# Another association of the per-image matrix, stores issued by ScalarE, a third chunk place, and another order in set-up and tail

## The chip, the cores and the metric

The kernel runs on one core of one Trainium2 chip. The metric is the device time of one execution in microseconds, as the median of several. TensorE (PE) multiplies matrices, VectorE (DVE), ScalarE (ACT) and GpSimd (POOL) work elementwise, and SyncE (SP) issues transfers. Each engine runs its own instructions in order and waits on semaphores.

## The reference

x is 8 images of 256 channels by 128 x 128 positions (n = 16384 tokens per image), float32. GroupNorm, linear attention, and a residual:

```python
y   = groupnorm(x, 32 groups)                       # per image
qkv = einsum('bchw,oc->bhwo', y, w_qkv) + b_qkv     # 16 heads of 16, q k v each
k   = layernorm16(k) * kln_w + kln_b                # std with ddof=1, eps added to the std
v   = layernorm16(v) * vln_w + vln_b
kv  = einsum('bnhd,bnhe->bhde', k, v) / n           # 16 x 16 per head and image
out = einsum('bnhd,bhde->bnhe', q, kv)
return x + out                                      # back in channel order
```

## The kernel before

**Work per image.** q is never formed. Since `out` is linear in y, each image has one 256 x 256 matrix M, and the output is M applied to y plus a shift. Two streams run at once on TensorE. For image b, every step of 256 tokens (64 steps per image, 512 in all) is projected to k and v in 15 columns per head (L907 to L910, fp16 split into high and low parts, so three matmuls per half and token tile). For the image before, `mix` (L934) multiplies 512 tokens of the normalised x, still held in a ring of 72 steps, with M (L943 to L945, three matmuls per half of the input channels), 69 steps later. After step 511 only mixes are left, 69 of them and a few held back.

**A step** runs through the engines so: TensorE projects; VectorE adds the bias (L728); ScalarE squares (L541); VectorE sums the squares (L736); ScalarE takes roots (L547); POOL adds epsilon and multiplies the two sigmas (L421, L425); VectorE inverts (L742); POOL scales V (L432); TensorE accumulates K by V in four 16 x 16 blocks per 32 x 32 matmul (L926), from step 72 on four steps at once, five steps behind. Besides, ScalarE normalises x (L526), casts it to fp16 (L535) and evacuates mixes from PSUM with scale and shift (L561); POOL makes the low part of the cast (L416). The places in each engine's program are a loop over steps, written by hand; the order of calls in it is the engine's order.

**The matrix.** From the accumulated sums S (block diagonal, `read_sums`, L744) come M and the shift: `multiply_u` (L955) makes U = S'G, with G = `g_mat`, 128 x 257 per group of eight heads; ScalarE copies U out of PSUM (`copy_u`, L565); `multiply_m` (L964) and `multiply_shift` (L973) make U'L, where L = `l_sc` is the layernorm matrix of v, block diagonal in 16 x 16 blocks and held 128 x 128, scaled for this image. That scaling takes per image a diagonal matrix (`spread_diagonals`, L711), a product with the mask that spreads it over rows (`spread_rows`, L949) and a product with L (`fold`, L717). VectorE adds the identity and splits M into fp16 parts (`add_diagonal`, `split_m`). The change is at step 1 to 4 of the next image, the scaling at steps 8 to 16.

**Statistics.** GroupNorm statistics of image b+1 are taken during image b from a second load of x in chunks of 128 x 512 (64 per image): VectorE's `bn_stats` at L676. The chunks have two places (`xs`, XSS = 2), and in image 0, when no output is stored yet, also the two output places (`o_sb`), PLACES = 4. `chunk_place` (L298) tells a chunk's place and which chunk was there before. The first image is loaded at once into the ring, 16 slots of two chunks per half, and its statistics are set-up: VectorE takes most, ScalarE 15 of the odd half's (BY_ACT) as sums and sums of squares.

**Queues.** All large transfers are on SP's queue, in the order of its loop: at each step the load of a unit of x (`load_unit`, L336, waits until POOL has freed the place), the chunks (`load_chunk`, L343, wait until VectorE has read the chunk two places back), then the store of this step's mix (`store`, L350, waits for the evacuation). An evacuation waits until the store before the last has landed (two output places; after image 7's first mix also the `xs` places).

**Set-up and tail.** Unread matmuls (`unread`, L979) run before step 0, started by counts of statistics. At step 511 ScalarE squares, evacuates one held mix, takes the roots, and evacuates the rest.

Of the kernel before, what the change touches and what calls it, by code (L numbers as in the profile page):

```python
# [5 lines left out]
B, C, H, W = 8, 256, 128, 128  # L6
N = H * W
HEADS, D = 16, 16
J = D - 1
P = 128  # L10
# [29 lines left out]
XSS = 2  # L40
# [11 lines left out]
BY_ACT = [(4, 1), (5, 1), (6, 1), (7, 1), (8, 0), (8, 1), (9, 0), (9, 1), (10, 0), (10, 1), (11, 0), (11, 1), (12, 1),  # L52
          (13, 0), (13, 1)]
# [22 lines left out]
def build(nc, x, w_qkv, b_qkv, kln_w, kln_b, vln_w, vln_b, consts, out):  # L76
# [9 lines left out]
    with ctx:  # L86
# [22 lines left out]
        l_mat = sb("l_mat", [P, 2, P], fp32)  # L109
        l_sc = sb("l_sc", [P, 2, P], fp32)  # L110
        s_mat = sb("s_mat", [P, 2, P], fp32)
        u_mat = sb("u_mat", [P, 2, C + 1], fp32)
# [21 lines left out]
        d_row = sb("d_row", [P, HALVES], fp32)  # L134

# [35 lines left out]
        l_mat2 = kv[:, 1, :, :, :].rearrange("p a h j -> p (a h j)")[:, 0:2 * P].rearrange("p (g c) -> p g c", g=2)  # L171
# [6 lines left out]
        u_out = [small[:, 0:C + 1], acc[:, 2 * PACK:2 * PACK + C + 1]]  # L178
# [59 lines left out]
        fold_ready = sem("fold_ready")  # L238
        fold_prod = sem("fold_prod")
        folded = sem("folded")  # L240
        s_ready = sem("s_ready")
        u_prod = sem("u_prod")
        u_ready = sem("u_ready")
# [82 lines left out]
        def _(sp):  # L326
# [23 lines left out]
            def store(k):  # L350
                b, u, half = k // ISTEPS, k % ISTEPS // 2, k % 2
                sp.wait_ge(evacuated, k + 1)
                sp.dma_start(out_v[b, :, half, u * UNIT:(u + 1) * UNIT], out_at(k))\
                  .then_inc(stored[out_place(k)[0]], 16)

            for c in range(PLACES):
                load_chunk(1, c)
            for s in range(STEPS + SHIFT):
# [8 lines left out]
                for k in mixes(s):  # L367
                    store(k)
# [5 lines left out]
        def _(pool):  # L374
# [21 lines left out]
            nc.gpsimd.tensor_tensor(l_mat[:, :, :], ql[:, None, :].to_broadcast(wide),  # L396
                                    vlw.rearrange("p (g c) -> p g c", g=2), ALU.mult).then_inc(setup_lw, 1)
            nc.gpsimd.tensor_tensor(l_mat2, el[:, None, :].to_broadcast(wide),
# [3 lines left out]
            nc.gpsimd.tensor_tensor(l_mat[:, :, :], l_mat[:, :, :], l_mat2, ALU.add).then_inc(setup_l, 1)  # L402
# [52 lines left out]
        def _(act):  # L455
# [109 lines left out]
            def copy_u(b):  # L565
                act.wait_ge(u_prod, b + 1)
                for g in range(2):
                    nc.scalar.activation(u_mat[:, g, :], u_out[g], ACT.Copy).then_inc(u_ready, 1)
# [15 lines left out]
            for w in range(STEPS + SHIFT - 1):  # L584
# [12 lines left out]
                if w == STEPS - 1:  # L597
                    evacuate(mixes(w + 1)[0])
                    roots(w)
                for k in mixes(w + 1):  # L600
                    if w != STEPS - 1 or k > mixes(w + 1)[0]:
                        evacuate(k)
# [10 lines left out]
        def _(dve):  # L613
# [20 lines left out]

            by_act = stats[:, 1, OWN:OWN + len(BY_ACT), :].rearrange("p n (k i) -> p n k i", k=2)
            wide_act = [P, len(BY_ACT), 2]

            dve.memset(acc[:, :], 0.0)
            dve.memset(gn_eps[:, :], GN_EPS / Y_SCALE ** 2)
            dve.memset(by_act[:, :, :, 0], UNIT / 2)  # L640
# [20 lines left out]
            own(dve.tensor_reduce(gl_max[:, 0:2], g_mat[:, :, 0:C], AX.X, ALU.max, apply_absolute_value=True))  # L661
# [49 lines left out]
            def spread_diagonals(b):  # L711
                if b >= 1:
                    dve.wait_ge(shift_prod, b)
                dve.tensor_scalar(s_mat[:, 0, :], ident[:, :], f_row[:, 0:1], None, ALU.mult)
                dve.tensor_scalar(s_mat[:, 1, :], ident[:, :], f_row[:, 1:2], None, ALU.mult).then_inc(fold_ready, 1)

            def fold(b):  # L717
                if b == 0:
                    dve.wait_ge(setup_scaled, 4)
                dve.wait_ge(fold_prod, b + 1)  # L720
                dve.tensor_tensor(l_sc[:, :, :], l_mat[:, :, :],
                                  small[:, 0:2 * P].rearrange("p (g c) -> p g c", g=2), ALU.mult).then_inc(folded, 1)
# [57 lines left out]
            for a in range(HALVES):  # L780
# [4 lines left out]
            placed[1] += len(BY_ACT)  # L785
            first_stats(range(EARLY, N // SLOT - 1))

# [3 lines left out]
            dve.scalar_tensor_tensor(by_act[:, :, :, 1], sums[:, :, None].to_broadcast(wide_act), 1.0 / 16,  # L791
                                     center[:, 1:2, None].to_broadcast(wide_act), ALU.mult, ALU.subtract)
            dve.scalar_tensor_tensor(by_act[:, :, :, 2], squared_sums[:, :, None].to_broadcast(wide_act), 0.5,
                                     mean2[:, :, None].to_broadcast(wide_act), ALU.mult,
                                     ALU.subtract).then_inc(stats_done, len(BY_ACT))
            first_stats(range(N // SLOT - 1, N // SLOT))
# [269 lines left out]
```

## Time and profile before

| | us |
|---|---|
| median of 3 runs | 2210.76 |
| range of the runs | 2208.64 to 2214.9 |
| profiled execution | 2212.66 |
| its span, first to last instruction | 2210.9 |

| engine | busy us | share of the span |
|---|---|---|
| PE | 2153.4 | 97% |
| DVE | 1657.6 | 75% |
| ACT | 1654.8 | 75% |
| POOL | 1428.7 | 65% |

Busy time of matmuls is counted with their overlapping ends, so the cost of one is read from the distance of two starts. On SPq and ACTq stand the issues of transfers, not the transfers. "Idle before" in a row is time in which the engine stood, with what ended it.

### The profile page before, as it was taken

What the parts mean: (1) busy time and instruction counts of PE and PEld (TensorE: products, weight loads), DVE (VectorE), ACT (ScalarE), POOL (GpSimd) and SP (SyncE); (2) the same over time, 40 slices, a digit from 0 to 9 for tenths busy, and PEclk for the clock granted to TensorE, in tenths of its full rate; (3) what the DMA queues carried; (4) which work ended last, traced back from release to release, by engine and by line L of the source; (5) the groups of instructions that cost most, each with busy time, mean ns of one, the idle gap of its engine ahead of it and who ended that gap; (6) DMA issues with size and microseconds to landing.
All of it is one profiled execution on the core that took longest, in us unless ns stands there. A gap on an engine that the chain in (4) does not pass through costs nothing.

```text
span 2210.9 us, 62776 instructions
## 1 busy us (share of the span) xinstructions
PE 2153.4 (97%) x25965; PEld 1091.2 (49%) x25965; DVE 1657.6 (75%) x2267; ACT 1654.8 (75%) x2662; POOL 1428.7 (65%) x2066
## 2 busy tenths in 40 slices
PE   5999999999999999999999999999999999999999
PEld 4444445445445555445555455454545455554444
DVE  6999878876888778887788868887687876666620
ACT  5777767777777777777777777777777777777755
POOL 1688966666666666666666666666666666666610
PEclk6999999999999999999999999999999999999999
DMA  9234147754666546665576646676366654344335
GB/s 348 81 106 129 34 154 230 222 190 139 206 217 218 170 141 221 217 219 157 158 222 215 216 134 191 208 228 191 122 204 214 218 187 130 122 133 130 116 144 200
DMA packets 205501, 391.35 MB, mean 177 GB/s; under 512 B 19360, under 2 KB 20640, under 8 KB 205216
## 3 DMA queue, kind: packets, MB, share of 16 engines
q1 hardware_dynamic: 204576, 386.74, 54.8%
q8 instruction: 205, 3.36, 0.6%
q14 instruction: 80, 0.66, 0.1%
q10 hardware_dynamic: 640, 0.59, 0.1%
HBM read 253.04 MB, written 134.22 MB: 175 GB/s over the span
## 4 chain that ended last, share of the span: by engine, by line
PE 80%; DVE 10%; DMA 4%; issue 2%; POOL 2%; ACT 1%; SPq 0%; ACTq 0%; DVEq 0%
PE prod L908 15%; PE prod L910 15%; PE prod L909 15%; PE blend L943 10%; PE blend L945 9%; PE blend L944 9%; PE acc L926 6%; DVE kv L728 3%; DVE sigma L736 2%; DVE stats L676 2%; DMA out<-o_sb 2%; DMA ring<-in_x 1%; DVE sig_kv L742 1%; POOL kv L432 1%; DMA xs<-in_x 1%
## 5 line engine op out<-in xcount | busy, mean ns | idle before, releaser
L728 DVE TENSOR_TENSOR kv<-prod,bias 128x960 f32<-128x960 f32 x512 | 590.5, 1153 | 267.1 <-PE acc L926 145.0
L541 ACT ACTIVATE sq<-kv 128x960 f32<-128x960 f32 x512 | 513.3, 1003 | 334.5 <-DVE kv L728 278.1
L908 PE MATMUL prod<-w_hi,ring 128*128 128x480 f16 x2048 | 750.1, 366 | 13.0 <-POOL ring L416 9.1
L909 PE MATMUL prod<-w_lo,ring 128*128 128x480 f16 x2048 | 749.5, 366 | 1.7 <-issue 1.7
L910 PE MATMUL prod<-w_hi,ring 128*128 128x480 f16 x2048 | 749.5, 366 | 0.5 <-issue 0.5
L736 DVE TENSOR_REDUCE sigma<-sq 128x64 f32<-128x960 f32 x512 | 586.4, 1145 | 139.8 <-ACT sq L541 138.4
L432 POOL TENSOR_TENSOR kv<-kv,sig_kv 128x512 f32<-128x512 f32 x512 | 543.3, 1061 | 101.8 <-DVE sig_kv L742 97.7
L416 POOL TENSOR_TENSOR ring<-xa,ring 128x512 f16<-128x512 f32 x448 | 520.5, 1162 | 3.3 <-ACT ring L535 3.3
L421 POOL TENSOR_TENSOR kv<-sigma,eps_h 128x64 f32<-128x64 f32 x512 | 167.9, 328 | 486.9 <-ACT sigma L547 486.9
L561 ACT ACTIVATE o_sb<-blend,shift,out_scale 128x512 f32<-128x512 f32 x480 | 367.2, 765 | 59.2 <-DMA out<-o_sb 37.6
L526 ACT ACTIVATE xa<-xa,y_shift,y_scale 128x512 f32<-128x512 f32 x448 | 359.5, 803 | 53.2 <-DMA xa<-in_x 52.7
L943 PE MATMUL blend<-ring,m_hi 128*128 128x512 f16 x1024 | 389.8, 381 | 3.4 <-ACT o_sb L561 2.4
L944 PE MATMUL blend<-ring,m_hi 128*128 128x512 f16 x1024 | 388.6, 379 | 0.0
L945 PE MATMUL blend<-ring,m_lo 128*128 128x512 f16 x1024 | 388.6, 379 | 0.0
L908 PEld LDWEIGHTS prod<-w_hi,ring 128*128 128x128 f16 x2048 | 201.9, 99 | 226.0 <-POOL ring L416 11.4
L910 PEld LDWEIGHTS prod<-w_hi,ring 128*128 128x128 f16 x2048 | 200.3, 98 | 216.4 <-issue 2.2
L909 PEld LDWEIGHTS prod<-w_lo,ring 128*128 128x128 f16 x2048 | 200.3, 98 | 212.6 <-issue 2.6
L535 ACT ACTIVATE ring<-xa 128x512 f16<-128x512 f32 x448 | 276.5, 617 | 1.5 <-PE blend L945 1.5
L676 DVE BATCH_NORM_STATS2 stats<-xs 128x6 f32<-128x512 f32 x416 | 262.9, 653 | 19.5 <-DMA xs<-in_x 18.5
L926 PEld LDWEIGHTS acc<-kv 128*32 128x32 f32 x16384 | 155.4, 109 | 82.0 <-issue 45.3
L926 PE MATMUL acc<-kv 128*32 128x32 f32 x16384 | 175.4, 198 | 9.7 <-POOL kv L432 9.5
L742 DVE RECIPROCAL sig_kv<-sig_kv 128x32 f32<-128x32 f32 x512 | 175.5, 343 | 10.5 <-POOL sig_kv L425 8.0
(136 smaller groups left out, 1087.0 us busy)
## 6 DMA issues: line engine op xcount, KB each, us to landing
out<-o_sb SPq DMA_DIRECT2D x480, 256.0 KB, 3.7
xa<-in_x SPq DMA_DIRECT2D x224, 512.0 KB, 4.6
xs<-in_x SPq DMA_DIRECT2D x416, 256.0 KB, 3.5
ring<-in_x SPq DMA_DIRECT2D x15, 1024.0 KB, 19.2
o_sb<-in_x SPq DMA_DIRECT2D x32, 256.0 KB, 2.7
out<-xs SPq DMA_DIRECT2D x32, 256.0 KB, 2.0
ring<-in_x SPq DMA_DIRECT2D x2, 512.0 KB, 18.2
ring<-in_L_conv_w_qkv SPq DMA_DIRECT2D x1, 768.0 KB
```

The source lines that it names most:

```text
L416: nc.gpsimd.tensor_tensor(y_lo(s), step_x(s), y_hi(s), ALU.subtract).then_inc(split_ready, 1)
L432: nc.gpsimd.tensor_tensor(v, v, sig_kv[:, s % SIGS, :, :, None].to_broadcast([P, GT, HEADS, D]), ALU.mult).then_inc(v_scaled, 1)
L541: nc.scalar.activation(sq[:, :].rearrange("p (t h j) -> p t h j", t=GT, j=J), kv[:, s % KVS, :, :, 0:J], ACT.Square).then_inc(squared, 1)
L728: dve.tensor_tensor(kv[:, s % KVS, :, :, 0:J], prod[:, 2 * (s % 2):2 * (s % 2) + 2, 0:KV].rearrange("p t (h j) -> p t h j", j=J), bias[:, ...
L736: dve.tensor_reduce(sigma[:, s % SIGS, :, :], sq[:, :].rearrange("p (t h j) -> p t h j", t=GT, j=J), AX.X, ALU.add).then_inc(summed, 1)
L908: pe.matmul(o, hi, w_hi[:, a, :], start=a == 0, stop=False)
L909: pe.matmul(o, hi, w_lo[:, a, :], start=False, stop=False)
L910: ins = pe.matmul(o, lo, w_hi[:, a, :], start=False, stop=a == HALVES - 1)
L926: ins = pe.matmul(acc[r:r + PACK, g * PACK:(g + 1) * PACK], kv[:, i, t, h:h + PACK // D, :], kv[:, i, t, HEADS + h:HEADS + h + PACK // D, ...
L943: pe.matmul(blend[:, half, :], m_hi[:, half, a, :], hi, start=a == 0, stop=False)
L944: pe.matmul(blend[:, half, :], m_hi[:, half, a, :], lo, start=False, stop=False)
L945: ins = pe.matmul(blend[:, half, :], m_lo[:, half, a, :], hi, start=False, stop=a == HALVES - 1)
```

## The change

- *Association.* The accumulation's two operands are exchanged, so S comes out transposed. L is kept packed as 128 x 32 (the one block of each row). T = S L, 32 columns per group (`multiply_t`), takes U's place; VectorE spreads it to block form with the mask (`spread_t`); M = G'T. ScalarE's copies of U, the diagonals and the spreading of rows go; `fold` scales the packed L by a 32 x 32 transpose of the scale.
- *Stores.* SP issues loads only. ScalarE issues each store itself, after the cast where there is one.
- *Third place.* XSS = 3, so PLACES = 5; `chunk_place` is adapted.
- *Set-up.* VectorE takes slots 12 and 13 whole, ScalarE the odd half of slot 14 (14 sums instead of 15, packed two to a place); VectorE takes slot 15 before it waits for ScalarE's sums; L's reduction to packed form is added; `unread` has other counts.
- *Tail.* At step 511 ScalarE evacuates and stores one mix before it squares.

```diff
-XSS = 2
+XSS = 3
-BY_ACT = [(4, 1), (5, 1), (6, 1), (7, 1), (8, 0), (8, 1), (9, 0), (9, 1), (10, 0), (10, 1), (11, 0), (11, 1), (12, 1),
-          (13, 0), (13, 1)]
+BY_ACT = [(4, 1), (5, 1), (6, 1), (7, 1), (8, 0), (8, 1), (9, 0), (9, 1), (10, 0), (10, 1), (11, 0), (11, 1), (14, 0),
+          (14, 1)]
-            return n % XSS, m // PLACES + (n - m) // XSS, n - XSS if n >= m + XSS else m - PLACES + n % XSS
+            i = (n - m) % XSS
+            return i, (m - 1 - i) // PLACES + 1 + (n - m) // XSS, n - XSS if n >= m + XSS else m - 1 - (m - 1 - i) % PLACES
...
-                for k in mixes(s):
-                    store(k)
...
+            def store(k):
+                b, u, half = k // ISTEPS, k % ISTEPS // 2, k % 2
+                act.wait_ge(evacuated, k + 1)
+                act.dma_start(out_v[b, :, half, u * UNIT:(u + 1) * UNIT], out_at(k))\
+                  .then_inc(stored[out_place(k)[0]], 16)
...
-                if w < STEPS:
+                due = list(mixes(w + 1))
+                if w == STEPS - 1:
+                    evacuate(due[0])
+                    store(due[0])
+                    squares(w)
+                    evacuate(due[1])
+                    roots(w)
+                    store(due[1])
+                    due = due[2:]
+                elif w < STEPS:
                     squares(w)
...
+                for k in due[:-1]:
+                    evacuate(k)
+                    store(k)
+                if due:
+                    evacuate(due[-1])
                 if w + 3 < STEPS:
                     high(w + 3)
+                if due:
+                    store(due[-1])
...
-                if 1 <= b <= B and j == 1 + later(b):
-                    copy_u(b - 1)
...
+            own(dve.tensor_reduce(l_mat[:, :, :], l_full.rearrange("p g (k c) -> p g c k", c=PACK), AX.X, ALU.add))
...
+                own(dve.transpose(f_turned[:, :, :], f_row[:, :, None].to_broadcast([P, 2, PACK])))
+                dve.tensor_tensor(l_sc[:, :, :], l_mat[:, :, :], f_turned[:, :, :], ALU.mult).then_inc(folded, 1)
+
+            def spread_t(b):
+                dve.wait_ge(t_prod, b + 1)
...
             first_stats(range(EARLY, N // SLOT - 1))
+            first_stats(range(N // SLOT - 1, N // SLOT))
             dve.wait_ge(setup_sums, 2 * len(BY_ACT))
...
-            first_stats(range(N // SLOT - 1, N // SLOT))
...
+                if 1 <= b <= B and j == 2 + later(b):
+                    spread_t(b - 1)
                 if w < STEPS:
                     add_bias(w)
...
-                if j == FOLD + 4 and b < B:
-                    spread_diagonals(b)
-                if j == FOLD + 8 and b < B:
+                if j == FOLD + 4 and b < B:
                     fold(b)
...
+                                                kv[:, i, t, HEADS + h:HEADS + h + PACK // D, :],
                                                 kv[:, i, t, h:h + PACK // D, :],
-                                                kv[:, i, t, HEADS + h:HEADS + h + PACK // D, :],
...
+                    ins = pe.matmul(t_out[:, g, :], s_mat[:, g, :], l_sc[:, g, :], start=True, stop=True,
+                                    skip_group_check=True)
...
-            for left, count in ((12, 10), (8, 10), (4, 7), (2, 4)):
-                pe.wait_ge(stats_done, 2 * IUNITS - left - (len(BY_ACT) if left > 4 else 0))
+            own = 2 * IUNITS - len(BY_ACT)
+            for left, count in ((10, 10), (6, 7), (4, 7), (2, 4), (0, 4)):
+                pe.wait_ge(stats_done, own - left)
```

ScalarE in one step of the main loop, before (sq are the squares, o_sb the evacuated mix, ring the cast, sigma the roots, xa the normalised x):

```order
L526 ACTIVATE xa<-xa,y_shift,y_scale 128x512
L541 ACTIVATE sq<-kv 128x960
L561 ACTIVATE o_sb<-blend,shift,out_scale 128x512
L535 ACTIVATE ring<-xa 128x512
L547 ACTIVATE sigma<-sigma 128x64
```

and with the change:

```order
L519 ACTIVATE xa<-xa,y_shift,y_scale 128x512
L534 ACTIVATE sq<-kv 128x960
L554 ACTIVATE o_sb<-blend,shift,out_scale 128x512
L528 ACTIVATE ring<-xa 128x512
L561 DMA out<-o_sb 128x512
L540 ACTIVATE sigma<-sigma 128x64
```

The store stands between the cast and the roots, and waits there for the evacuation.

TensorE at the second and third step of a later image, before (prod is the projection, small and acc hold U, then M and the shift):

```order
L910 MATMUL prod<-w_hi,ring 128x480
L960 MATMUL small<-g_mat,s_mat 128x257
L960 MATMUL acc<-g_mat,s_mat 128x257
L908 MATMUL prod<-w_hi,ring 128x480
...
L970 MATMUL small<-l_sc,u_mat 128x128 x4
L975 MATMUL acc<-u_mat,l_sc 128x1 x2
```

and with the change:

```order
L916 MATMUL prod<-w_hi,ring 128x480
L959 MATMUL acc<-l_sc,s_mat 128x32 x2
L914 MATMUL prod<-w_hi,ring 128x480
...
L970 MATMUL small<-t_mat,g_mat 128x128 x4
L975 MATMUL acc<-g_mat,t_mat 128x1 x2
```

T's two products of 32 columns stand where U's two of 257 stood, and M and the shift keep their place; what they read has changed sides.

ScalarE around step 511, before:

```order
L547 ACTIVATE sigma<-sigma 128x64
L541 ACTIVATE sq<-kv 128x960
L561 ACTIVATE o_sb<-blend,shift,out_scale 128x512
L547 ACTIVATE sigma<-sigma 128x64
L561 ACTIVATE o_sb<-blend,shift,out_scale 128x512 x5
```

and with the change:

```order
L540 ACTIVATE sigma<-sigma 128x64
L554 ACTIVATE o_sb<-blend,shift,out_scale 128x512
L561 DMA out<-o_sb 128x512
L534 ACTIVATE sq<-kv 128x960
L554 ACTIVATE o_sb<-blend,shift,out_scale 128x512
L540 ACTIVATE sigma<-sigma 128x64
L561 DMA out<-o_sb 128x512
```

One evacuation and its store are now ahead of the last squares; behind this piece evacuations and stores alternate, with nothing between them.

## Rows read from the trace of the kernel before

**Rows 1.** Busy us by stretch: sum, PE, PEld, DVE, ACT, POOL, PEclk, DMA, GB/s.
```profile
120.00:180.00 60.00, 57.41 (x867) 28.09 (x854) 60.00 (x85) 46.08 (x78) 53.58 (x78) 1.00 0.38 108
1400.00:1800.00 400.00, 395.43 (x4837) 199.72 (x4836) 317.20 (x426) 306.92 (x487) 267.90 (x387) 1.00 0.64 201
```

**Rows 2.** Timeline of PE at the third image's end: start, us, instruction.
```profile
800.73 0.60 PE L960 MATMUL small<-g_mat,s_mat 128*128 128x257 f32 x2
...
801.60 0.36 PE L908 MATMUL prod<-w_hi,ring 128*128 128x480 f16 x1
...
804.10 1.05 PE L970 MATMUL small<-l_sc,u_mat 128*128 128x128 f32 x8
805.00 0.50 PE L975 MATMUL acc<-u_mat,l_sc 128*128 128x1 f32 x4
805.36 0.36 PE L908 MATMUL prod<-w_hi,ring 128*128 128x480 f16 x1
```

**Rows 3.** Timeline of PE, 853 to 855 us: the spreading of rows.
```profile
854.07 0.61 PE L952 MATMUL small<-s_mat,tab 128*128 128x128 f32 x4
854.52 0.37 PE L908 MATMUL prod<-w_hi,ring 128*128 128x480 f16 x1
```

**Rows 4.** Who waited for whom, whole run: us in total, times, longest.
```profile
ACT o_sb L561 <- DMA out<-o_sb: 37.6, 61, 1.8
...
PEld acc L926 <- POOL kv L432: 36.7, 65, 2.6
...
PE acc L926 <- POOL kv L432: 9.5, 13, 2.1
```

**Rows 5.** Waits of SP's queue, whole run, same columns.
```profile
SPq L348 <- DVE stats L676: 838.2, 316, 20.5
```

**Rows 6.** Timeline of ACT, 637 to 646 us: two evacuations.
```profile
637.46 0.76 ACT L561 ACTIVATE o_sb<-blend,shift,out_scale 128x512 f32<-128x512 f32 x1
...
645.65 0.78 ACT L561 ACTIVATE o_sb<-blend,shift,out_scale 128x512 f32<-128x512 f32 x1 [0.48 <-DMA out<-o_sb]
```

**Rows 7.** Timeline of SP's queue, the store of the first one.
```profile
641.62 0.43 SPq L353 DMA_DIRECT2D out<-o_sb  x1
```

**Rows 8.** Timeline of PE at the first image's end.
```profile
275.38 1.16 PE L970 MATMUL small<-l_sc,u_mat 128*128 128x128 f32 x8 [0.95 <-ACT u_mat L568]
```

**Rows 9.** Timeline of DVE in the first image, 104 to 118 us.
```profile
104.72 0.75 DVE L714 TENSOR_SCALAR s_mat<-ident,f_row 128x128 f32<-128x128 f32 x1
...
105.68 1.14 DVE L728 TENSOR_TENSOR kv<-prod,bias 128x960 f32<-128x960 f32 x1
...
117.98 0.39 DVE L721 TENSOR_TENSOR l_sc<-l_mat,small 128x256 f32<-128x256 f32 x1
```

**Rows 10.** Timeline of DVE in set-up, 48 to 56 us.
```profile
48.92 2.47 DVE L631 BATCH_NORM_STATS2 stats<-ring 128x6 f32<-128x512 f32 x4 [1.27 <-DMA ring<-in_x]
52.22 0.17 DVE L790 TENSOR_TENSOR kv<-kv 128x15 f32<-128x15 f32 x1 [0.82 <-ACT kv L480]
...
55.14 0.95 DVE L799 BATCH_NORM_AGGREGATE chan<-stats 128x2 f32<-128x51 f32 x2
```

**Rows 11.** Timeline of PE behind the last step.
```profile
2111.50 0.39 PE L943 MATMUL blend<-ring,m_hi 128*128 128x512 f16 x1 [1.98 <-ACT o_sb L561]
...
2118.26 0.87 PE L960 MATMUL small<-g_mat,s_mat 128*128 128x257 f32 x2
...
2119.41 0.38 PE L943 MATMUL blend<-ring,m_hi 128*128 128x512 f16 x1
```

**Rows 12.** Timeline of ACT at step 511.
```profile
2109.77 1.00 ACT L541 ACTIVATE sq<-kv 128x960 f32<-128x960 f32 x1 [0.81 <-DVE kv L728]
```

**Rows 13.** Line L353, the stores' issues: count, ns min/median/max, first and last start.
```profile
L353 SPq DMA_DIRECT2D out<-o_sb x480: 332/431/1725, 288.5 to 2205.8; - x160
L353 SPq DMA_DIRECT2D out<-xs x32: 332/332/333, 2129.4 to 2208.4; - x32
```

**Rows 14.** Timeline of ACT in the tail.
```profile
2195.96 0.78 ACT L561 ACTIVATE xs<-blend,shift,out_scale 128x512 f32<-128x512 f32 x1 [0.52 <-PE blend L945]
```

More of the change, by code:

```diff
@@ L170, in build @@
         first_y = kv[:, 4, :, :, :].rearrange("p a h j -> p (a h j)")[:, 0:HALVES * STEP].rearrange("p (a t) -> p a t", a=HALVES)
-        l_mat2 = kv[:, 1, :, :, :].rearrange("p a h j -> p (a h j)")[:, 0:2 * P].rearrange("p (g c) -> p g c", g=2)
+        l_full, l_full2 = (kv[:, 1, :, :, :].rearrange("p a h j -> p (a h j)")[:, i * 2 * P:(i + 1) * 2 * P]
+                           .rearrange("p (g c) -> p g c", g=2) for i in range(2))
         prod = ctx.enter_context(nc.psum_tensor("prod", [P, 4, 512], fp32))
@@ L176, in build @@
         small = ctx.enter_context(nc.psum_tensor("small", [P, 512], fp32))
-        u_out = [small[:, 0:C + 1], acc[:, 2 * PACK:2 * PACK + C + 1]]
+        t_out = acc[:, 2 * PACK:4 * PACK].rearrange("p (g c) -> p g c", g=2)
         shift_out = acc[:, 512 - HALVES:512]
@@ L790, in _ @@
             own(dve.tensor_tensor(mean2, sums, sums, ALU.mult))
[L791 to L795, printed above, removed]
-            first_stats(range(N // SLOT - 1, N // SLOT))
+            dve.scalar_tensor_tensor(by_act[:, :, 1], sums, 1.0 / 16, center[:, 1:2].to_broadcast([P, len(BY_ACT)]),
+                                     ALU.mult, ALU.subtract)
+            dve.scalar_tensor_tensor(by_act[:, :, 2], mean2, -2.0, squared_sums, ALU.mult,
+                                     ALU.add).then_inc(stats_done, len(BY_ACT))
             dve.wait_ge(stats_done, 2 * IUNITS)
@@ L947, in mix, with multiply_t, multiply_m @@
                 ins.then_inc(mixed, 1)
-            def spread_rows(b):
-                pe.wait_ge(fold_ready, b + 1)
+            def multiply_t(b):
+                pe.wait_ge(folded, b + 1)
+                pe.wait_ge(s_ready, b + 1)
                 for g in range(2):
-                    ins = pe.matmul(small[:, g * P:(g + 1) * P], mask, s_mat[:, g, :], start=True, stop=True)
-                ins.then_inc(fold_prod, 1)
-            def multiply_u(b):
+                    ins = pe.matmul(t_out[:, g, :], s_mat[:, g, :], l_sc[:, g, :], start=True, stop=True,
+                                    skip_group_check=True)
+                ins.then_inc(t_prod, 1)
+            def multiply_m(b):
                 if b == 0:
                     pe.wait_ge(setup_scaled, 4)
-                pe.wait_ge(s_ready, b + 1)
-                for g in range(2):
-                    ins = pe.matmul(u_out[g], s_mat[:, g, :], g_mat[:, g, :], start=True, stop=True,
-                                    skip_group_check=True)
-                ins.then_inc(u_prod, 1)
-            def multiply_m(b):
-                pe.wait_ge(u_ready, 2 * (b + 1))
-                pe.wait_ge(folded, b + 1)
+                pe.wait_ge(t_ready, b + 1)
                 for g in range(2):
@@ L999, in _ @@
                     square_over_group(b + 1)
-                if b < B and j == FOLD + 7:
-                    spread_rows(b)
                 if 1 <= b <= B and j == 3 + later(b):
```

66 lines of the change are left out of this document (24 added, 42 removed).

## The prediction

> **What bounds the kernel now.** I read the busy time by stage first. In the first image VectorE is busy 60.00 of 60 us; later TensorE is (395.43 of 400 us), with ScalarE at 306.92 [rows 1]. So early a VectorE instruction saved is time saved, and later a TensorE instruction saved is; ScalarE has nearly a quarter of each stretch to spare.
>
> Then TensorE's timeline where one image hands over to the next: what stands there besides projection and mixing is pure extra time, and the next start behind each group prices it [rows 2, 3].
>
> Then who waits for whom. TensorE's only repeated stall in the main loop is the accumulation waiting for POOL's scaled V: 9.5 us in 13 waits, the longest 2.1. Its weight loads wait for the same in 65 places, 36.7 us in all [rows 4]. So V arrives just in time, and anything that makes ScalarE or VectorE late by some tenths stops TensorE now and then. What makes them late are transfers: ScalarE's evacuations waited 37.6 us for earlier stores to land [rows 4]. The reason is SP's queue, where stores stand behind chunk loads that wait for VectorE's statistics, 838.2 us in all [rows 5]. One case: an evacuation starts at 637.46 and takes 0.76, so it ends at 638.22. Its store is issued at 641.62, 3.4 us later, and the evacuation at 645.65 had to wait for it, 0.48 us [rows 6, 7].
>
> **The change part by part.**
>
> *Association.* Per image TensorE's product U (S with G, four passes of 257 columns) goes from 800.73 to 801.60, 0.87 us. The new product T (S with the packed L) has four passes of 32 columns. No row shows it. Four passes of one column take 0.36 (805.00 to 805.36), and eight of 128 take 0.90 (804.10 to 805.00), so four take 0.45 [rows 2]. T lies between, nearer the small one: 0.39. Saved 0.48 (0.42 to 0.51) at the six handovers to images 2 to 7, all TensorE-bound: **2.9**.
>
> *Row spreading.* Its four passes fill 854.07 to 854.52, 0.45 us [rows 3]; they go. Image 0's lie where VectorE is the bound and count nothing; seven remain: **3.1**.
>
> *First handover.* There M also waits 0.95 us for ScalarE's copies of U [rows 8]. They vanish, and VectorE's spreading of T comes in their place. Its nearest row is the 128x256 product out of PSUM, 0.39 [rows 9], and it runs under the second half of the projection. With U's 0.48 that is 1.4; VectorE's own work there may keep some, so **1.2**. At later handovers the same 0.39 lies ahead of an add of the bias that must wait for the projection anyway: nothing. If that cover were gone it would cost 6 x 0.39.
>
> *VectorE in image 0.* The two diagonals fill 104.72 to 105.68, 0.96, and the scaling of L 0.39 [rows 9]: 1.35 go. In come a 32x32 transpose and a 128x64 product. The transpose has no row; the 128x256 product above bounds each from above (0.78 together), and at least they cost nothing. I take 0.5: **0.8** saved, VectorE being the bound. The same in later images is covered by TensorE.
>
> *Set-up.* VectorE waits 1.27 us for slot 14 and 0.82 for ScalarE's sums, and aggregates at 55.14 [rows 10]. With slots 12 and 13 its own, slot 14's odd half ScalarE's, and slot 15 ahead of the wait for the sums, both waits (2.09) fill with work. What is added is one statistic (2.47 for four, so 0.62) and one reduction of L, at most 0.4 (the 128x256 product). Left is 1.1. TensorE's warm-up matmuls start a few statistics later and may hold the mean by 0.3: **0.8** (0 to 1.3).
>
> *Tail.* Now step 511 squares before it evacuates, and TensorE sits idle 1.98 us up to 2111.50 for that evacuation [rows 11]. ScalarE itself is idle 0.81 ahead of these squares of 1.00 [rows 12], so an evacuation put first starts up to 1.8 sooner. But the squares, and with them the last V, then come some 0.45 later (the end of that evacuation and a store's issue). What is left at the accumulation I put at 0.7, between 0 and 1.8. U takes 2118.26 to 2119.41 there, 1.15 [rows 11], T some 0.4: another 0.7. Together **1.4**. The bubble ahead of the last image's first mix waits for the previous mix and stays.
>
> *Stores on ScalarE, third place.* SP keeps loads alone. Stores go out when their evacuation ends, some 3 us sooner in cases like that of [rows 6, 7], and a chunk's load waits for the place three chunks back instead of two. Of TensorE's 9.5 us I leave the longest wait (2.1) where it is; it comes once, with the regrouping of the accumulation, which stays. Of 7.4 I take **5** (0 to 7.4): late loads of x remain.
>
> What it costs is ScalarE's issue of 512 stores. An issue takes 0.332 us alone and 0.431 in the median beside other issues [rows 13]; on ScalarE no store is shown. In the main loop it stands behind the cast to fp16 (evacuate, cast, store, root). Queued behind it are the root and with it POOL, V and the accumulation. If the issue runs while the cast executes (0.6 us) it costs nothing; if the cast must end first, the root comes up to 0.43 later. I take nothing, because ScalarE's spare time is large and the root mostly waits for VectorE's sum anyway. In the tail there is no cast: evacuate, store, evacuate. An evacuation takes 0.78 and then ScalarE sits idle 0.52 for the mix [rows 14]. An issue of 0.332 and two hand-overs fit into 0.52, one of 0.431 hardly. I charge **-0.5** for the few doubled evacuations around step 70 and edges.
>
> The Trainium skill (Perfetto Trace Analysis, Per-instruction lifecycle) says that a DMA issue holds the issuing engine's sequencer until its descriptors are made, while activations wait in a queue of their own; by this the issue overlaps the cast. No row of this run shows a store issued beside an activation.
>
> *Sum.* 2.9 + 3.1 + 1.2 + 0.8 + 0.8 + 1.4 + 5 - 0.5 = 14.7 us. The profiled execution took 2212.66, so 2198.0; it lies 1.9 above the median of the runs, 2210.76. On that footing **2196 us**.
>
> **Rivals.**
>
> *A. The transfers gain nothing from the move.* The same 16 engines carry the same bytes; if stores are late because transfers are long, not because they start late, the 5 us stay. For it: in the example the store took 4.0 us to land, and the loads are still there. Against: it was issued 3.4 us late. Then 9.7 us are saved: 2201. The Trainium skill (DMA: Bandwidth & Descriptors, Issuing engines are not separate DMA queues) speaks for this rival: issuing from another engine saves only sequencer time. By that rule the sum loses its largest term; what it leaves out is a queue that stands still with a store behind it [rows 5].
>
> *B. Slower: the store holds ScalarE's root.* If an issue runs in series with the cast, each root, and with it V, is up to 0.5 us late. TensorE then waits in the 65 places where its weight loads wait already, on average half of that delay: 16 us. In the tail each evacuation becomes 0.78 + 0.5 + 0.1 = 1.38 against 1.30, so 64 x 0.08 = 5 more. No stall is cured: 21 - 9.7 = 11 us slower, 2222. It decides from a delay of 0.3 us (65 x 0.15 = 9.7). Against: issues alone take 0.332, and the cast covers that.
>
> *C. Only the tail turns ScalarE-bound.* With an issue of 0.53 under load the cycle is 1.44: 64 x 0.14 = 9 us given back, gain 5.7, 2205. Against: SP issues nothing in the tail, and all 32 stores out of the xs places took 0.332 or 0.333 [rows 13].
>
> **How the numbers follow.** Forecast 0.63, A 0.18, C 0.10, B 0.09. A measurement of this kernel tells about 0.3%, 6.6 us, from no change: below 2204.1 is faster, above 2217.4 slower. The forecast (but 0.02) and nearly all of A are faster, with a little of C: 0.76. Most of C and the rest are the same: 0.15. B makes slower: 0.09. The range: all 7.4 of the stalls, 1.3 in the set-up and the better ends of the other bounds give 18.5, and a run at the lower edge of the scatter 2188; no stall cured and the issue at 0.431 in the tail (64 x 0.04 = 2.6) leave 6 or 7, with scatter 2207. That covers the forecast, A and half of C.
>
> **What would show it.** In the profile of the changed kernel: T's four passes under 0.45 us from start to next start; no four passes ahead of step 15; the accumulation's waits for POOL down from 9.5 to about 4 us; evacuations waiting for stores well under 37.6 us; the aggregation near 54 us; the tail's evacuations still 1.30 apart. I am wrong if the roots start later behind VectorE's sums than now, if evacuations in the tail are over 1.30 apart, or if the accumulation's waits don't shrink.

## The result and the profile after

The changed kernel takes **2190.76 us**, the median of four runs (2188.68 to 2193.0), against 2210.62 before on the same chip: a ratio of 0.9908, 95% interval 0.989 to 0.9926. That is 19.9 us faster; forecast were 14.7. The profiled execution took 2193.0 us, its span 2191.0, which is 19.9 under the span of before, so the two traces can be compared stage by stage. Starts in the two traces, in us:

| point | before | after | gain so far |
|---|---|---|---|
| first projection | 60.49 | 61.10 | -0.61 |
| M of the first image | 275.38 | 273.76 | 1.63 |
| M of the third image | 804.10 | 795.99 | 8.11 |
| M of the fifth image | 1331.25 | 1319.96 | 11.29 |
| last projection pass | 2106.16 | 2087.50 | 18.65 |
| end | 2210.90 | 2191.00 | 19.90 |

The set-up lost time, the first image gained 2.2, the TensorE-bound middle 17.0, the tail 1.2.

Busy time by stretch, columns as in [rows 1]. TensorE now stands 0.31 us in 400 instead of 4.57; the first image is still VectorE's:

```profile
120.00:180.00 60.00, 57.43 (x875) 28.19 (x867) 60.00 (x85) 46.11 (x79) 53.90 (x78) 1.00 0.39 110
1400.00:1800.00 400.00, 399.69 (x4862) 201.72 (x4860) 318.76 (x431) 309.49 (x493) 271.46 (x393) 1.00 0.63 198
```

PE at the third image's end, against [rows 2]. T's passes last 0.36 from their start to the next projection's (793.12 to 793.48), where U's took 0.87; M and the shift stay as they were:

```profile
793.12 0.53 PE L959 MATMUL acc<-l_sc,s_mat 128*128 128x32 f32 x4
793.48 0.37 PE L914 MATMUL prod<-w_hi,ring 128*128 128x480 f16 x1
...
795.99 1.05 PE L970 MATMUL small<-t_mat,g_mat 128*128 128x128 f32 x8
796.88 0.50 PE L975 MATMUL acc<-g_mat,t_mat 128*128 128x1 f32 x4
797.25 0.36 PE L914 MATMUL prod<-w_hi,ring 128*128 128x480 f16 x1
```

Waits of the whole run (us, times, longest), against [rows 4]: what is left of the evacuations' waits lies in the tail, and of the accumulation's two one is the regrouping (2.1):

```profile
PEld acc L932 <- POOL kv L425: 18.9, 40, 2.6
...
ACT o_sb L554 <- DMA out<-o_sb: 5.9, 5, 2.9
...
PE acc L932 <- POOL kv L425: 2.7, 2, 2.1
```

ACT and its queue in one step of the main loop. The store goes out at 638.43, 0.03 us behind the evacuation's end (as in 511 of 512), while the cast that began at 638.30 executes; the root then waits for VectorE's sum, not for the issue:

```profile
637.64 0.76 ACT L554 ACTIVATE o_sb<-blend,shift,out_scale 128x512 f32<-128x512 f32 x1
638.30 0.62 ACT L528 ACTIVATE ring<-xa 128x512 f16<-128x512 f32 x1
638.43 0.35 ACTq L561 DMA_DIRECT2D out<-o_sb  x1
639.17 0.26 ACT L540 ACTIVATE sigma<-sigma 128x64 f32<-128x64 f32 x1 [0.26 <-DVE sigma L743]
```

The set-up, first PE, then DVE, against [rows 10]. VectorE aggregates at 53.64 instead of 55.14, as planned, but the 32 warm-up matmuls run in one row to 56.85 and hold the mean; VectorE waits 2.77 us for it (0.47 before):

```profile
47.45 9.56 PE L982 MATMUL blend<-w_hi 128*128 128x480 f16 x32 [9.24 <-DVE stats L633]
56.85 0.28 PE L897 MATMUL small<-chan,tab 128*128 128x2 f32 x2
```

```profile
53.64 0.77 DVE L805 BATCH_NORM_AGGREGATE chan<-stats 128x2 f32<-128x51 f32 x2
57.17 0.16 DVE L690 COPY gmean<-small 128x2 f32<-128x2 f32 x1 [2.77 <-PE small L897]
```

The row starts at 47.45 instead of 45.28, and it is slow at first. The granted clock is at its lower level (1.2 GHz) up to 53.40, and 15 of the matmuls stand some 0.40 us apart instead of 0.20; before, it rose at 48.10, behind eight matmuls. One stretch of each trace, before first, columns as above (the clock is the third number from the end):

```profile
50.00:52.00 2.00, 0.87 (x5) 0.20 (x2) 1.40 (x3) 2.00 (x6) 0.00 (x0) 1.00 0.86 317
50.00:52.00 2.00, 2.00 (x7) 0.73 (x5) 2.00 (x5) 2.00 (x7) 0.00 (x0) 0.50 1.03 378
```

### The profile page after: what moved, and what is told of

It reads as the page before. It is cut to its first block, busy times and chain, and to the rows that moved or that the text cites. A ratio compares the mean times of both kernels' runs of the same rounds, so it can differ in the third digit from the quotient of the medians.

```text
span 2191.0 us, 62693 instructions
## 1 busy us (share of the span) xinstructions
PE 2145.2 (98%) x25934; PEld 1084.1 (49%) x25934; DVE 1648.2 (75%) x2269; ACT 1643.1 (75%) x2642; POOL 1428.9 (65%) x2066
## 4 chain that ended last, share of the span: by engine, by line
PE 88%; DVE 8%; DMA 1%; issue 1%; ACT 0%; POOL 0%; SPq 0%; ACTq 0%; DVEq 0%
PE prod L914 17%; PE prod L916 17%; PE prod L915 17%; PE blend L949 11%; PE blend L951 10%; PE blend L950 10%; PE acc L932 6%; DVE kv L735 3%; DVE sigma L743 2%; DVE stats L679 2%; DMA ring<-in_x 1%; DVE sig_kv L749 1%; PE blend L982 1%; DVE stats L633 1%; PE small L970 0%
## 5 line engine op out<-in xcount | busy, mean ns | idle before, releaser
L554 ACT ACTIVATE o_sb<-blend,shift,out_scale 128x512 f32<-128x512 f32 x474 | 361.5, 763 | 22.9 <-PE blend L951 15.5
L418 POOL TENSOR_TENSOR sig_kv<-kv 128x32 f32<-128x32 f32 x512 | 153.4, 300 | 40.1
## 6 DMA issues: line engine op xcount, KB each, us to landing
ring<-in_x SPq DMA_DIRECT2D x2, 512.0 KB, 18.3
```

Source lines behind the costliest of these rows:

```text
L554: nc.scalar.activation(out_at(k), blend[:, half, :], ACT.Identity, scale=out_scale[:, b % 2, half:half + 1], bias=shift[:, b % 2, half:hal ...
```

## The experiments

Two theories on the largest gain, the accumulation's waits. **Stores late:** stores stood behind chunk loads on SP; ScalarE's issue cured that. **Third place:** the chunk loads themselves no longer stand. Ratios are to the runs of before on the same chip; "gain" is (1 - ratio) times 2210.7, so the changed kernel's is 20.3.

| kernel | median us | ratio, 95% interval | gain us |
|---|---|---|---|
| the change | 2190.76 | 0.9908, 0.989 to 0.9926 | 20.3 |
| u1_two_places | 2194.44 | 0.9928, 0.9916 to 0.9941 | 15.9 |
| u2_stores_sp | 2190.47 | 0.9909, 0.9895 to 0.9922 | 20.1 |
| u3_both | 2198.93 | 0.995, 0.9938 to 0.9963 | 11.1 |
| s1_store_first | 2195.04 | 0.9931, 0.9918 to 0.9945 | 15.3 |
| x2_stores_ahead | 2188.84 | 0.991, 0.9897 to 0.9924 | 19.9 |
| a1_spreading_back | 2196.19 | 0.994, 0.9928 to 0.9953 | 13.3 |
| w1_warm_up | 2191.08 | 0.9917, 0.9904 to 0.9931 | 18.3 |
| d1_two_issues | 2231.61 | 1.0107, 1.0091 to 1.0122 | -23.7 |
| y1_before_ahead | 2202.74 | 0.9957, 0.9944 to 0.997 | 9.5 |
| w2_warm_up_count | 2191.06 | 0.9904, 0.9891 to 0.9918 | 21.2 |
| b2_all | 2188.73 | 0.989, 0.9875 to 0.9905 | 24.3 |

**Which of the two moved the transfers.** Three kernels undo one or both on the changed kernel.

```diff
u1: -XSS = 3
    +XSS = 2
```

> The changed kernel with two places of its own for chunks of x instead of three; stores stay on ScalarE. Late-store theory (the stalls were stores late behind chunk loads on SP; the stores' move cured them, the third place adds little): VectorE's statistics wait for loads again, some 10 to 20 us in all, but the accumulation's waits for POOL stay near 3 to 4 us, and the time is 0 to 3 us above the changed kernel's 2190.8, so 2191 to 2194. Rival (the third place did it, the move of the stores nothing): the accumulation waits some 9 to 11 us again, and the time is 6 to 8 us above, 2197 to 2199. Rival A of the prediction (neither did anything): 2191, and the accumulation's waits unchanged.

```diff
u2: SP, behind the chunk loads of a step
    +                for k in mixes(s):
    +                    store(k)
    ScalarE: every call of store(...) taken out
```

> The changed kernel with the stores back in SP's queue behind the loads; the third place stays. Late-store theory: the chunk loads wait less on SP than before the change, because a place is free earlier, so stores are late in fewer cases, but still late; evacuations wait for stores 10 to 40 us in all, accumulation waits 5 to 9 us, time 3 to 6 us above the changed kernel, 2194 to 2197. Rival third place: 2191, accumulation waits near 3. Rival A: 2191, and evacuations that wait for stores cost nothing. Side effect to be read apart: ScalarE no longer issues stores in the tail, worth at most 0.5 us.

u3 has both edits.

> Both undone: stores in SP's queue and two places; the association, the set-up and the tail's order stay as changed. Late-store theory: the accumulation waits for POOL 8 to 11 us as before the change, and the time is 6 to 9 us above the changed kernel, 2197 to 2200; then 11 to 14 us of the gain of 19.9 belong to the association, set-up and tail. Rival A: at most 2 us above, 2193, and the association's share of the gain is 18 us.

Waits of u3: with both undone they are about those of before, although the association stays changed:

```profile
ACT xa L527 <- DMA xa<-in_x: 55.1, 75, 2.7
PEld acc L929 <- POOL kv L433: 39.8, 69, 2.6
ACT o_sb L562 <- DMA out<-o_sb: 31.9, 57, 1.8
DVE stats L676 <- DMA xs<-in_x: 26.1, 41, 2.0
...
PE acc L929 <- POOL kv L433: 10.7, 15, 2.1
```

u1, stores on ScalarE and two places: the evacuations wait no more, but VectorE still waits for chunks, and the accumulation in 8 places:

```profile
PEld acc L932 <- POOL kv L425: 25.9, 50, 2.5
...
DVE stats L679 <- DMA xs<-in_x: 16.7, 28, 1.7
...
ACT o_sb L554 <- DMA out<-o_sb: 6.8, 5, 2.9
...
PE acc L932 <- POOL kv L425: 5.1, 8, 2.1
```

u2, stores on SP and three places: hardly anything waits, and no row of VectorE's statistics waiting for chunks is left:

```profile
PEld acc L929 <- POOL kv L433: 19.0, 40, 2.6
...
PE acc L929 <- POOL kv L433: 2.8, 3, 2.1
```

So my theory fell for the pair, and u2 came out where its rival had it: the third place alone gives the whole of it (u2 against u3: 9.0 us), ScalarE's stores alone about half (u1 against u3: 4.8; their intervals just touch, but the accumulation's waits fall from 10.7 to 5.1), and beside the third place they add nothing. In u2 478 of 512 stores are issued within 0.2 us of their evacuation's end, with SP still in charge: once the chunk loads don't stand, neither does what is behind them.

**Is it the queue's order?** If both edits only keep stores from standing behind a waiting load, the order alone should do. x2 is u3, y1 the kernel before the change, each with two loops swapped in SP's program:

```diff
+                for k in mixes(s):
+                    store(k)
                 b, j = (s + 1) // ISTEPS, (s + 1) % ISTEPS
                 if b + 1 < B:
                     ...
-                for k in mixes(s):
-                    store(k)
```

> As the run with both undone (two places, stores in SP's queue, 2198.9), but in each step SP issues the stores ahead of that step's chunk loads instead of behind them. Theory standing queue (what costs is that stores and loads of x stand behind a chunk load that waits for VectorE; the third place and ScalarE's stores are two cures of the same thing): evacuations wait for stores under 10 us in all instead of 31.9, and the time falls by 3 to 5 us to 2194 to 2196, as with stores on ScalarE and two places (2194.4). Rival (the lateness only moves to the chunk loads, which now stand behind evacuations): VectorE's waits for chunks grow from 26 to 40 us or more, and the time stays at 2198 or more.

> The kernel before the change with one thing altered: in each step SP issues the stores ahead of that step's chunk loads. Theory standing queue: the late stores and late loads of x, and nothing else, made the accumulation wait; in the pair with the association changed this order was worth 2198.9 - 2188.8 = 10.1 us; here the same, 2199 to 2203, with evacuations that wait for stores under 5 us instead of 37.6 and accumulation waits of 2.5 to 4 us instead of 9.5. Rival (the order helps only with the shorter handover of the new association): 2205 or more.

Waits of x2, two places and SP alone:

```profile
DVE stats L676 <- DMA xs<-in_x: 10.1, 20, 1.3
...
PE acc L929 <- POOL kv L433: 3.1, 4, 2.1
...
ACT o_sb L562 <- DMA out<-o_sb: 1.3, 2, 0.7
```

And of y1:

```profile
PE acc L926 <- POOL kv L432: 3.2, 3, 2.1
...
ACT o_sb L561 <- DMA out<-o_sb: 2.4, 2, 1.6
```

The order alone does as much as the change's two edits: 8.8 us from u3 to x2, 9.5 from the kernel before to y1. For y1 that is what was expected; x2 I had expected at 2194 to 2196, since I took the order to be worth no more than ScalarE's stores. VectorE's waits for chunks fell too, from 26.1 to 10.1, where the rival expected them to grow: it had waited because its own loads stood behind waits in the same queue. What costs is a queue in which transfers that are ready stand behind one that isn't. SP's waits for statistics still add up to 686.4 us in x2; the accumulation hardly notices them.

**What a store costs on ScalarE.** s1 issues it ahead of the cast, d1 issues two halves.

```diff
s1:              if due:
                     evacuate(due[-1])
    +                store(due[-1])
                 if w + 3 < STEPS:
                     high(w + 3)
    -            if due:
    -                store(due[-1])
d1: +                for h in range(2):
    +                    act.dma_start(out_v[..., u * UNIT + h * STEP:u * UNIT + (h + 1) * STEP],
    +                                  out_at(k)[:, h * STEP:(h + 1) * STEP]).then_inc(...)
```

> The changed kernel with each step's last store issued straight after its evacuation, ahead of the cast to fp16. If the cast covers the issue in the changed kernel (my theory): now the issue waits for the evacuation's end with nothing behind it, so cast and root start some 0.3 to 0.4 us later each step; VectorE's and POOL's work waits for it where there is no slack; accumulation waits for POOL go from 3 to 6 to 15 us and the time is 2 to 10 us above the changed kernel, 2193 to 2201. Rival (the issue was never covered, it cost its 0.34 us in the changed kernel too, or ScalarE's slack hides it anyway): the same time within 1 us, 2190 to 2192, and roots at the same distance behind VectorE's sums.

> The changed kernel with each store issued by ScalarE as two of half the columns, so two issues of some 0.34 us instead of one, in packets of 1 KB instead of 2 KB. Theory (an issue is covered by the cast in the main loop, and in the tail there is room for one: evacuations that follow each other at once stand 1.25 us apart against TensorE's 1.295): nothing in the main loop, in the tail 0.78 + 0.03 + 0.68 + 0.1 = 1.59 us per evacuation, so some 62 x 0.3 = 18 us more, 2205 to 2212. Rival B (the second issue outlasts the cast and holds the root): 3 to 10 us more from the main loop on top, 2212 to 2220. Rival issue costs nothing (the sequencer issues while the engine evacuates): 2190 to 2193.

In s1 the cast waits for the issue, 0.47 us a step, 207.2 us in 437 places:

```profile
637.12 0.76 ACT L554 ACTIVATE o_sb<-blend,shift,out_scale 128x512 f32<-128x512 f32 x1
637.92 0.34 ACTq L561 DMA_DIRECT2D out<-o_sb  x1
638.36 0.63 ACT L528 ACTIVATE ring<-xa 128x512 f16<-128x512 f32 x1 [0.47 <-ACT o_sb L554]
```

So in the changed kernel the cast does cover it. Scaled V is ready 0.45 to 0.69 us ahead of most accumulations there, 0.24 in s1: that slack took most of the delay, and among the accumulation's waits only the regrouping is in the main loop. The time is 4.3 us up all the same, in the range expected, but not by the cause expected. Between the two traces the way from the first M to the last projection is 3.4 us longer: gaps of TensorE told of below make 2.4, and the accumulations start 0.9 later in all, in small pieces. Waits of 6 to 15 us, as I had expected, did not come.

d1 was dearer than both theories had it, 41 us over the change. In the tail the two issues take 0.82 us, not 0.68, and evacuations stand 1.73 apart:

```profile
2179.55 0.78 ACT L554 ACTIVATE o_sb<-blend,shift,out_scale 128x512 f32<-128x512 f32 x1 [0.96 <-ACT o_sb L554]
2180.36 0.82 ACTq L562 DMA_DIRECT2D out<-o_sb  x2
2181.29 0.78 ACT L554 ACTIVATE xs<-blend,shift,out_scale 128x512 f32<-128x512 f32 x1 [0.96 <-ACT o_sb L554]
```

From the last projection to the end that is 133.2 us against 103.5. Between the first M and the last projection 11.1 more: two issues outlast the cast, and the accumulation waits 12.9 us in 14 places. One issue is covered, two are not, in the tail and in the loop.

**The row spreading put back** (constants multiplied, a product nobody reads):

```diff
+                if b < B and j == FOLD + 7:
+                    for g in range(2):
+                        pe.matmul(small[:, g * P:(g + 1) * P], mask, ident[:, :], start=True, stop=True)
```

> The changed kernel with the four passes of the row spreading put back on TensorE at step 15 of each image, as products of constants that nobody reads. By the prediction's term (seven images at 0.45 us, TensorE being the bound): 3.1 us above the changed kernel, 2194, and 0.45 us from the first of these passes to the next projection's start. Rival (the passes fill time in which TensorE would wait anyway, for POOL's scaled V or a projection's input): within 1 us, 2190 to 2192, with the accumulation's slack of 0.46 to 0.69 behind POOL shrinking instead.

```profile
844.99 0.61 PE L1003 MATMUL small<-ident,tab 128*128 128x128 f32 x4
845.43 0.37 PE L914 MATMUL prod<-w_hi,ring 128*128 128x480 f16 x1
```

0.44 us each time, as forecast, and the accumulation's waits are unchanged. The median is up by more than the 3.1 expected, 5.4 (7.0 by ratio); in the trace the way from the first M to the end is 4.4 longer. 3.1 of that are these passes. Gaps at other places of TensorE's program take 2.1 more than in the changed kernel, and the tail 0.7. Against that, the granted clock, which in the changed kernel's trace is at 1.2 GHz from 299.16 to 302.58, did not fall here; the same instructions take 2.74 us instead of 4.31 there, 1.6 less. So the trace bears out the 0.44, but the median, with all this in it, can't confirm the 3.1.

**The set-up, and those gaps.** w1 takes 12 warm-up matmuls out and starts the first of them three statistics earlier; w2 puts 12 back in the first image, where TensorE waits anyway:

```diff
w1: -            for left, count in ((10, 10), (6, 7), (4, 7), (2, 4), (0, 4)):
    +            for left, count in ((13, 10), (8, 4), (4, 4), (0, 2)):
w2: w1, and ahead of project(s, 0)
    +                if 4 <= s < 16:
    +                    unread(1)
```

> The changed kernel with 20 unread warm-up matmuls ahead of the group's mean instead of 32, and the first of them 3 statistics earlier. Theory (in the set-up the 32 warm-up matmuls, 8.9 to 9.6 us in one row, and not VectorE, hold the mean: VectorE waits 2.1 to 2.8 us for it): the mean starts within 0.2 us of VectorE's aggregates, at 53.5 to 54.6, the first projection at 58 to 59 instead of 59.8 to 61.1, and the time is 1 to 2.5 us below the changed kernel, 2188.3 to 2189.8. Rival (fewer matmuls leave the granted clock at its lower level when projection begins): the first projections take twice as long and the time is 0 to 6 us above, 2191 to 2197.

> The run with 20 warm-up matmuls (2191.1) with the 12 that were taken out put back at steps 4 to 15 of the first image, one a step, where TensorE waits for VectorE anyway. Theory (TensorE's unexplained gaps stand at fixed counts of its instructions, multiples of 64 matmul and weight-load records, and which work they hit is set by how many come ahead; the 12 missing ones moved them, and that ate the 2.4 us that the set-up gained): the gaps over 0.25 us return to the records 10176, 17088, 24000, 37824 and 44736 of the changed kernel's trace and hold together under 3 us, the first projection stays at 58 to 59, and the time is 2187.5 to 2189.5. Rival (the set-up's gain is lost elsewhere, in the first image or the clock): 2190.5 to 2192, with the gaps moved or not.

w1 did in the set-up what it should, the mean at 54.31 and the first projection at 58.67, 2.4 us sooner than in the changed kernel's trace (1.5 sooner than the mean of the eight traces with the long row). Fewer matmuls and their earlier start share that; the clock rose at 50.30. At the last projection 0.07 of it was left. TensorE lost it in six gaps such as this, for which the row names nothing that it waited for:

```profile
349.16 0.37 PE L914 MATMUL prod<-w_hi,ring 128*128 128x480 f16 x1
350.53 0.36 PE L915 MATMUL prod<-w_lo,ring 128*128 128x480 f16 x1 [1.01 <-issue]
```

I counted TensorE's records in time order: matmuls, weight loads, and the waits for semaphores of its sequencer (544 of 52414 in the changed kernel), which my expectation of w2 left unnamed. In w1 the six gaps stand at records 8128, 15040, 21952, 28864, 35776 and 42688, 6912 (27 times 256) apart, 4.5 us together. In the changed kernel there are three, at 24000, 37824 and 44736, 1.7 us. In w2, with the count restored, they stand at 10176, 17088, 24000 and 37824, 2.4 us: places where other runs with this count have theirs. So that part of the theory is shown: the place follows the number of instructions ahead. How much the gaps hold does not: in the nine traces with this count it is 1.2 to 4.1 us, so that 2.8 more in w1 may be that trace's own. The time that I expected of w2 did not come (2191.06 against 2187.5 to 2189.5 in us, in the rival's range; by ratio it gains 21.2). Its first projection is at 59.85, because the granted clock was at its lower level, 1.2 GHz, from 55.05 to 58.47. Busy time and clock of w2:

```profile
52.00:54.00 2.00, 0.58 (x2) 0.11 (x2) 1.93 (x7) 0.57 (x1) 0.00 (x0) 1.00 0.35 132
54.00:56.00 2.00, 1.62 (x7) 0.85 (x8) 0.95 (x5) 0.00 (x0) 0.00 (x0) 0.76 0.00 0
56.00:58.00 2.00, 2.00 (x7) 0.75 (x8) 1.06 (x4) 1.36 (x4) 0.00 (x0) 0.50 0.00 0
```

w1 and b2, with the same matmuls there, kept 1.00 from 52 us on. The change's long row of warm-up matmuls holds the mean; the shorter one lost the clock in one of three traces.

**All together.** b2 has x2's order with three places, w2's warm-up, and the last image's split M in memory that is free by then, so that VectorE need not wait for the last mix of the image before.

```diff
+        m_last = sq[:, 0:4 * P].bitcast(fp16).rearrange("p (i g a c) -> p i g a c", i=2, g=2, a=HALVES)
...
-                if b >= 1:
+                if 1 <= b < B - 1:
                     dve.wait_ge(mixed, ISTEPS * b)
```

> What the runs point to, together: stores on SP ahead of each step's chunk loads, three places, the 20 warm-up matmuls with 12 at steps 4 to 15, and the last image's split M in memory of its own, so that VectorE needn't wait for the previous image's last mix. Theory: 1 us for the issues that ScalarE is rid of, 2.4 for the set-up and 0.9 for the wait of 1.05 us ahead of the last image's first mix, from 2190.8: 2186.5 (2185.5 to 2188). Rival (set-up gain does not last): 2188.5 to 2190.

Ahead of the last image's first mix TensorE now stands 0.71 instead of 1.05:

```profile
2100.56 0.39 PE L951 MATMUL blend<-ring,sq 128*128 128x512 f16 x1 [0.71 <-DVE sq L775]
```

Its median is 2.0 us under the changed kernel's, its ratio the lowest of all (0.989), but the intervals overlap, and 2188.73 lies in the rival's range: likely a little faster, not shown.

## Why the prediction was right, and where it was not

Sign and range were right, and the time was 5.2 us lower than forecast. Some of that is luck: 3.2 us of the difference between the two traces lie in gaps that the sum did not have. By the steps of the sum:

- **Association, 2.9:** right. 0.87 - 0.36 = 0.51 at six handovers, 3.1.
- **Row spreading, 3.1:** right; put back, it costs 0.44 at each place.
- **First handover and VectorE in image 0, 1.2 + 0.8:** right together. From the first projection to the first M it takes 212.66 instead of 214.90, 2.2 us less. The transpose and the product, which had no row, fill 105.34 to 106.01, 0.67 where I took 0.5:

```profile
105.34 0.22 DVE L720 STREAM_TRANSPOSE f_turned<-f_row 128x64 f32<-128x64 f32 x1
105.59 0.50 DVE L721 TENSOR_TENSOR l_sc<-l_mat,f_turned 128x64 f32<-128x64 f32 x1
106.01 1.15 DVE L735 TENSOR_TENSOR kv<-prod,bias 128x960 f32<-128x960 f32 x1
```

- **Set-up, 0.8:** this step failed. VectorE's part came (1.5 us sooner), but of the warm-up I had written that it "may hold the mean by 0.3"; VectorE's wait for it grew from 0.47 to 2.77, and is 1.66 to 2.77 in the eight traces with this set-up. The warm-up starts 2.2 us later, and its matmuls take twice as long up to the clock's rise, which came at 50.79 to 53.40 instead of 48.10; where it rises later the mean mostly starts later. The first projection starts in the eight traces at 59.61 to 61.10, 60.2 in the mean, against 60.49 in the trace of before: a gain of 0.3 on average, and a loss of 0.61 in the profiled run.
- **Tail, 1.4:** 104.74 - 103.50 = 1.24 from the last projection to the end, with what ScalarE's issues cost there. In u2, which has the changed order and SP's issues, it is 1.89, so the term was a little low.
- **Stalls, 5 of 7.4:** right in kind, mis-sized, and of the two edits that it put together the third place does all of it alone. Summing over the traces how much later than its usual distance from the projection each accumulation starts, between 285 and 2075 us, gives 10.2 before and 2.3 after: 7.9. By the row I had read it is 9.5 - 2.7 = 6.8 [rows 4]; it seems that this row leaves out a part of what the weight loads ahead had waited. Late loads of x, for which I had kept 2.4 back, hardly remain. The runs u2, x2 and y1 gain 8.8 to 9.5 by it, without ScalarE issuing anything.
- **Issue on ScalarE, -0.5:** about -1.0. Against u2, whose SP issues the stores, the changed kernel's trace takes 0.65 us longer from the last projection on and 0.4 from the first M to there.
- **Not in the sum:** TensorE's gaps at fixed counts, 4.9 us before and 1.7 after, 3.2. They stood in the trace of before (the longest is shown at the end), where I had called the accumulation's wait TensorE's only repeated stall. The middle's 17.0 are so 3.1 + 3.1 + 7.9 + 3.2 = 17.3 in these two traces; how much of the 3.2 belongs to the change is open, since y1, with the same instructions on TensorE as before, has 3.1 instead of 4.9.

**Rival A** (the transfers gain nothing from the move, 2201) fell by its time, since the third place cured the waits; but for the stores' move beside the third place it was right. With three places it makes no difference which engine issues the stores, 0.9908 and 0.9909. That agrees with the Trainium skill (DMA: Bandwidth & Descriptors, Issuing engines are not separate DMA queues). With two places it makes 4.8 us, because the queue that the stores left stood still. **Rival B** needs two issues a step; with one the cast covers it, and the issue starts while the cast executes. By the Trainium skill (Perfetto Trace Analysis, Per-instruction lifecycle) the sequencer is ready for its next instruction once an activation stands in the wait queue; the rows at 638.30 and 638.43 agree. **Rival C** is real at 1.73 us a cycle and absent at one issue, where evacuations that follow each other at once stand 1.25 apart (2100.65 and 2101.90) and TensorE's mixes 1.295: a margin of 0.045 us. Its cycle of 1.44 in the prediction is 0.03 too long by its own terms (0.78 + 0.53 + 0.1).

## What to carry to other kernels

Read the queue's waits before blaming the engine that issues: a transfer that is ready should not stand behind one that waits, and swapping two loops in the queue's program (y1) can be worth as much as another buffer or another issuing engine. Put an issue where an activation of at least its length executes, and once only. A product that one engine must finish ahead of the critical chain, such as a warm-up, is part of that chain.

## What the hardware showed that I had not expected

All 50 gaps over 0.25 us that TensorE shows between 310 and 2075 us in the 13 traces, other than waits of the accumulation for V, have two things in common. The number of TensorE's records ahead of the late matmul's weight load is 192 more than a multiple of 256 (with the sequencer's waits for semaphores counted; by matmuls and weight loads alone there is no such pattern). And the last matmul ahead of the gap starts 2.5 to 4.0 us behind the start of an accumulation of four steps, which itself has 128 matmuls and 128 weight loads in 1.3 us. The gaps last 0.3 to 2.2 us, the longest in the kernel before, and hold 1.2 to 4.9 us per run. Of these boundaries of 256 records, some 170 in this stretch of a run, 2 to 6 show one. Over all 13 traces 85 boundaries lie at that distance from an accumulation, and all 50 gaps are among them.

```profile
1525.00 0.37 PE L910 MATMUL prod<-w_hi,ring 128*128 128x480 f16 x1
1527.41 0.36 PE L908 MATMUL prod<-w_hi,ring 128*128 128x480 f16 x1 [2.05 <-issue]
```

This is the longest, of the kernel before. The Trainium skill (Runtime: NRT & Kernel Launch, Instruction fetch mechanics) says that an engine's instructions are brought in by blocks of 256 and that crossing into one is mostly hidden. The traces show these blocks. Among the DMA queues of the changed kernel (packets, MB, share of 16 engines) is one for instructions, whose 204 packets have 16 KB each, one for every 256 of TensorE's 52414 records:

```profile
q8 instruction: 204, 3.34, 0.7%
```

I took its packets and the boundaries in order. In all 50 gaps the boundary's packet ended 1.2 to 1.6 us before TensorE went on, and at none of the 2225 boundaries of these stretches did TensorE go on less than 1.0 us behind it. In the case shown, the packet ran from 1524.96 to 1525.84. The boundary before had been passed at 1522.13, as the accumulation began, so that TensorE was through 256 records within 3 us, and the next block was not there yet. So the gaps are waits for TensorE's own instructions, and the "mostly" of the Trainium skill fits: not hidden is a block that comes due right behind a short burst of so many records. Why a packet starts 0.2 us behind the boundary before it in one case and 2.9 in another, and so how long a gap lasts, is open.

For measurements it means that a difference of 2 to 3 us between two traces of this kernel can lie in these gaps alone, and that an edit which changes the number of TensorE's instructions moves their places.
